# When four loads of token rows are issued, and which engine masks the last chunk, in a fused attention and mixture-of-experts layer

**Profile.** How to read it: one execution, slowest core, us unless ns; L and a number is a source line. 1 busy time by engine, 2 the same in 40 slices (tenths; PEclk the granted TensorE clock), 3 DMA queues, 4 the chain that set the end, 5 groups by cost and what they waited for, 6 DMA issues and landing times. The chain is left out here.

```text
span 978.3 us, 25174 instructions
## 1 busy us (share of the span) xinstructions
PE 926.0 (95%) x7588; PEld 729.7 (75%) x7594; DVE 697.6 (71%) x3195; ACT 531.6 (54%) x1248; POOL 511.0 (52%) x685
## 2 busy tenths in 40 slices
PE   4689999999999989999999889999999999999997
PEld 4356565666666666666666569999999999989996
DVE  5868989877878768887787835555555554568887
ACT  2573555555655546555665645555555555564442
POOL 9342443577777767767776725444444444431010
PEclk9699999999999999999999999999999999999999
DMA  9486463554555554443442042222222221248884
GB/s 246 123 255 212 172 214 116 141 150 133 159 154 143 145 145 132 131 135 116 134 139 85 19 114 67 66 64 67 66 67 64 66 67 53 76 154 218 234 224 132
DMA packets 139765, 127.12 MB, mean 130 GB/s; under 512 B 17338, under 2 KB 121908, under 8 KB 139636
## 3 DMA queue, kind: packets, MB, share of 16 engines
q1 hardware_dynamic: 116336, 68.94, 25.9%
q0 software_dynamic: 20592, 56.43, 18.4%
q10 hardware_dynamic: 2708, 0.15, 0.2%
HBM read 57.15 MB, written 42.60 MB: 102 GB/s over the span
## 5 line engine op out<-in xcount | busy, mean ns | idle before, releaser
L1464 DVE CUSTOM_DVE_ANT_0 att_masked_st<-att_m_ps,att_mask_st 128x128 bf16<-128x128 f32 (+1 forms) x1024 | 308.6, 352 | 82.7 <-PE att_m_ps L1046 38.2
L858 ACT ACTIVATE att_probs<-att_t_ps 128x512 f32<-128x512 f32 x384 | 229.5, 599 | 187.7 <-PE att_t_ps L1071 151.4
L1706 POOL DMA_INDIRECT y_scratch<-moe_y,moe_row_now x136 | 131.2, 965 | 153.8 <-DVE moe_y L1960 111.3
L666 POOL DMA_INDIRECT slot_x<-xs,att_slot_now x128 | 127.8, 998 | 71.6 <-PE att_t_ps L1071 39.2
L1954 DVE TENSOR_TENSOR moe_hidden<-moe_gate,moe_up_ps 128x352 f32<-128x352 f32 x136 | 70.9, 521 | 111.5 <-ACT moe_gate L1881 109.1
L1881 ACT ACTIVATE moe_gate<-moe_gate_ps 128x352 f32<-128x352 f32 x136 | 63.1, 464 | 97.1 <-PE moe_up_ps L1766 97.1
L1783 PE MATMUL moe_y_ps<-w_down,moe_hidden_t 128*128 (+1 forms) x816 | 114.0, 276 | 1.5 <-DVE moe_y L1960 1.2
L673 POOL TENSOR_SCALAR_AFFINE_SELECT att_probs<-att_probs 128x512 f32<-128x512 f32 x128 | 83.7, 663 | 41.4 <-PE att_t_ps L1069 22.9
L1783 PEld LDWEIGHTS moe_y_ps<-w_down,moe_hidden_t 128*128 128x128 f32 (+1 forms) x816 | 101.8, 191 | 3.0 <-issue 2.7
L1464 DVE DVE_READ_ACCUMULATOR2_ANT att_row_max<- 128x1 f32 x1024 | 84.3, 82 | 0.1
L1069 PE MATMUL att_t_ps<-att_odd_stack,att_k_stack 97*128 97x512 f32 x192 | 80.6, 422 | 3.5 <-DMA att_odd_stack<-att_neg_max 3.5
(11 more groups left out here) (269 smaller groups left out, 2097.7 us busy)
## 6 DMA issues: line engine op xcount, KB each, us to landing
att_k_stack<-att_qk_parts POOLq DMA_DIRECT2D x96, 128.0 KB
slot_x<-xs POOLq DMA_DIRECT2D x17, 516.0 KB, 3.6
xs<-slot_x SPq DMA_DIRECT2D x34, 258.0 KB, 2.9
xs<-xn_scratch SPq DMA_DIRECT2D x32, 256.0 KB
mlp_rows<-y_scratch POOLq DMA_DIRECT2D x16, 512.0 KB, 5.4
even_stack<-att_qk_parts SPq DMA_DIRECT2D x192, 32.0 KB
att_odd_stack<-att_qk_parts SPq DMA_DIRECT2D x192, 32.0 KB
first_words<-in_L_attn_hidden_states SPq DMA_DIRECT2D x8, 512.0 KB, 8.0
```

The costliest lines, as they stand in the source:

```text
L666: pool.indirect_dma_start(env["slot_x"][:], bass.IndirectOffsetOnAxis(ap=slot_now[c.parity][:, col:col + 1], axis=0), xs[c.parity][:, t, k ...
L858: act.activation(probs[:, m % PT, :], t_ps[m % 2][:], ACT.Exp).then_inc(exp_done, 1)
L1464: last = dve.tensor_tensor_reduce(out=masked_st[m % 2][:, part], in0=m_ps[m % 2][:, part], in1=mask_st[:, SEQ - width:], scale=1.0, scalar ...
L1706: pool.indirect_dma_start(env["y_dram"][:], bass.IndirectOffsetOnAxis(ap=row_now[q.parity][:, t:t + 1], axis=0), y[c.parity][:], None).the ...
```

**Timings so far.**

| what | value |
| --- | --- |
| median of 3 runs | 979.71 us (977.4 to 981.52) |
| the profiled execution's own time | 980.29 us |
| its span | 978.3 us |
| mean granted TensorE clock | 0.982 |
| TensorE matmul busy | 926.0 us, 95% |
| VectorE busy | 697.6 us, 71% |
| ScalarE busy | 531.6 us, 54% |
| GpSimd busy | 511.0 us, 52% |
| TensorE busy from 84 to 576 us (attention) | 476.68 of 492 us |

**Task.**

```python
xn = _layernorm(x)
# attention, per sequence and head
scores = einsum('bhse,bhte->bhst', Q, K) * scale
scores = where(causal, scores, -1e9)
attn = softmax(scores)
ctx = einsum('bhst,bhtd->bhsd', attn, V)
# experts: each token's row goes to its two best experts
logits = einsum('bsh,he->bse', xn, Wr)
topk_w, topk_idx = top_k(softmax(logits), 2)
out = x + attention_and_mlp(xn) + experts(xn, topk_w, topk_idx)
```

**Change tried.** The load of `xs` for chunk c stands in the step in which the last scatter of chunk c - 2 is issued. Its place in the step was worked out from that scatter's pair (`row`); in steps 3 to 10 it is now place 2, the end of the step, wherever the pair is 2 or later. Of the table's entries four differ: chunk 3 goes from (step 4, place 1) to (4, 2), chunk 4 from (5, 1) to (5, 2), chunk 8 from (8, 1) to (8, 2), chunk 9 from (9, 1) to (9, 2). In the last chunk the last four units of each sequence get the mask by an added matmul as well (8 matmuls of 512 columns), GpSimd's 8 selects there are gone, and the products with V wait for the exponential instead of the select.

```diff
@@ XS_AT
         for c in range(2, chunks):
             step, row = when(2 * TPC * (c - 1) - 1)
-            turn = (2 * row + 5) // 8
+            turn = 2 if 2 <= row and step < LATE + W_STEPS else (2 * row + 5) // 8
             XS_AT[step + turn // 3, turn % 3] = c
@@
+        def selected(c, u):
+
+            return u >= 2 * GROUPS and c.index < last_chunk
@@ gpsimd, step
-                        if 2 * pair % UNITS >= 2 * GROUPS:
+                        if selected(p, 2 * pair % UNITS):
                             keep_causal(p, 2 * pair)
                             keep_causal(p, 2 * pair + 1)
@@ tensor, score_unit
-                    last = pe.matmul(by_lane, keys, q[rows, g, lanes, queries], start=True, stop=(u >= 8), skip_group_check=True)
-                    if u < 8:
+                    last = pe.matmul(by_lane, keys, q[rows, g, lanes, queries], start=True, stop=selected(c, u), skip_group_check=True)
+                    if not selected(c, u):
                         last = pe.matmul(by_lane[:, :, 0:P], ident_b[:], mask_ts[:, lanes, :], start=False, stop=True, skip_group_check=True)
@@ tensor, probs_times_v
-                    if u < GROUPS:
+                    if not selected(c, 2 * u):
                         pe.wait_ge(exp_done, 2 * UNITS * c.index + 2 * (n + 1))
                     else:
                         pe.wait_ge(causal_done, GROUPS * (2 * c.index + b) + 2 * (u - GROUPS + 1))
```

**Predicted.** TensorE was taken to bound the kernel in attention. 979.7 less 2.8 (stall), 1.7 (low clock) and 0.5 (masks) gave 974.7 us, shaded to a forecast of 975.6 us; range 972.0 to 980.0 us.

**Effect.** Change in run time: -0.47%.

| what | before | after |
| --- | --- | --- |
| median | 979.47 us (19 runs) | 974.57 us (19 runs, 972.76 to 979.65) |
| ratio | 1 | 0.9953 (95% interval 0.9940 to 0.9966), 4.6 us |
| the profiled execution's own time, span | 980.29 us, 978.3 us | 975.54 us, 973.8 us |
| first expert matmul starts at | 573.47 us | 565.43 us |

The 4.6 us are the ratio's; the two medians lie 4.9 us apart.

What follows compares the result with a forecast made beforehand.

Steps and rivals of the forecast that it cites:

- The stall and where it comes from: Attention, chunk 9: TensorE idles 2.77 us for maxima queued behind chunk 8's load in SyncE's queue; moved, they land in about 3 us.
- The stall's size: Attention, chunk 9: 2.8 us of idle TensorE plus 1.7 us of low clock go; may be shorter in timed runs.
- The masks: Last chunk: eight mask matmuls cost 1.9 us, ended select waits and TensorE idle time return most; 0.5 us gain.
- The way to slower: GpSimd waits about 3 us at scatters, TensorE idles 2 us in four chunks, clock drops; about 984 us; slower by over 0.5%: 0.06.

**Why the prediction came true in the sum, and where a term of it failed.**

The prediction was 975.6 us (972.0 to 980.0), with 974.7 us as its plain sum: 4.5 us from the stall that one load causes, 0.5 us from the masks. The kernel takes 974.57 us, a ratio of 0.9953 (0.9940 to 0.9966) to the kernel before. The main cause of this outcome is double: the load of chunk 8 no longer goes out late in front of the maxima (moved alone, it brings 3.4 us, ratio 0.9965), and GpSimd's selects at attention's end are gone (the masks moved alone bring 2.6 us, ratio 0.9973). Their intervals reach from 1.9 to 4.9 us and from 0.9 to 4.5 us, so which of the two is the larger is not settled.

**The stall and where it comes from: right.** The step said that TensorE's wait of 2.77 us before chunk 9, and the low clock after it, come from the load of chunk 8 in SyncE's queue. With only that load moved the wait is gone, the granted clock is full where it was 0.84 and 0.82, and the traced stretch is 4.34 us shorter, against 2.8 + 1.7 predicted. The maxima go out 1.2 us earlier against the steps before them, as against "about 1 us", and land 2.9 us after their issue, as against "about 3 us".

What the prediction left open the runs filled in: SyncE's wait for the scatters alone makes no stall (kept without the bytes: none), 512 KB of copies alone make none (sent without the wait: none), both together do (1.13 us of wait). The queue's order tells why. The ten query stacks behind the load must wait for VectorE in any case, and either delay alone hides behind that wait. One after the other they do not: SyncE's wait ends only at about 347 us, and issuing the two transfers takes it another 1.8 to 2.0 us (1.0 us where they stand at the end of the step), so the stacks start 2.1 to 2.3 us late and the maxima right behind them.

The landings of the maxima, read from their semaphore in the traces, split the stall in two. In the six traces without it the maxima of chunk 9 are issued 15.0 us after those ahead of them and land 2.8 to 2.9 us after their issue. In the three traces with it they are issued 1.2, 1.2 and 1.6 us later, and land 5.4, 3.9 and 3.4 us after their issue. Some 1.0 us of the delay is absorbed, and the rest is TensorE's wait of 2.77, 1.27 and 1.13 us. So the later issue is much the same each time; what changes from one execution to the next is how long the small transfer takes to land among the late bytes and the stacks.

GpSimd's load of 528 KB of weights goes out at the same time. By the Trainium skill, "DMA: Bandwidth & Descriptors", section "Issuing engines are not separate DMA queues", DMAs issued by different engines run on the same 16 DMA engines and interleave. No run here moves that load, so its part in the slow landings is not shown.

**The stall's size: right for one execution, likely too large for the typical one.** The prediction took 4.5 us from one trace, and shaded it since the stall might be shorter elsewhere. In traces it was: those of the kernel before, of the masks moved alone, and of wait and copied bytes together take 33.88, 32.36 and 30.65 us from the maxima issued at 340 us to those at 374 us, against 29.54 us in all the others: 4.34, 2.82 and 1.11 us lost. The waits of 2.77 and 1.27 us are followed by a low clock that costs another 1.5 us or so (4.34 - 2.77, 2.82 - 1.27), the wait of 1.13 us by none. All four loads moved together are timed at 2.5 us (ratio 0.9974, 0.9959 to 0.9988; 1.2 to 4.0 us), which leaves out 4.5; chunk 8's alone is timed at 3.4, with an interval that holds it.

The Trainium skill, "TensorE: Matmul & The Clock Gate", "Part 1: The HAM clock gate", holds that the gate knows two levels, 1.2 and 2.4 GHz. By that a window at 0.66 or 0.84 is a mean over time at either level, and the trace agrees: from 363.5 to 366.5 us, inside the two windows of 0.84 and 0.82, the granted clock of the kernel before is 0.50, the lower level.

**The masks: the term that failed.** "I count 0.5 us of gain" was far too small: alone they bring 2.6 us (ratio 0.9973, 0.9954 to 0.9991), and 2.2 us in the trace. 1.0 us lies in the last chunk: with the whole change TensorE's waits for the selects and for the context before the last projection fall from 3.2 to 0.5 us, which leaves about 1.7 us as the price of the eight mask matmuls, near the 1.9 that was said. (The prediction's own row, four in 1.03 us, gives 0.26 us each and 2.1 us in all, and not 0.23 and 1.9.) It named two of the waits, 1.6 us, and not the others. The other 1.2 us of the gain it did not see at all. They are in the change from attention to the experts: GpSimd's first work in the next block comes 7.31 us after its last select in every trace that ends with one, and the other engines start with it. With four idle selects given back to GpSimd, on a tile that nobody reads, the distance from the last output projection to the first expert matmul rose from 2.96 to 4.87 us, and the kernel to 977.49 us. GpSimd, busy half the time, set the start of the next block although its last select, in the kernel before, ends at 565.4 us and TensorE's last matmul of attention at 570.9. The idle of 7.31 us stood in the trace of before; what GpSimd does in it is not shown.

**Two errors, one sum.** The loads gave rather less than said in the typical execution, the masks rather more. That the sum met the time to 1 us is owed to that, and that is luck.

**The way to slower did not come.** In the trace GpSimd never waited for a moved load in steps 3 to 10; the largest waits of the scatters there are for TensorE's scores. The steps that follow the moved loads of chunks 4 and 9 are as long as before. The load of chunk 3 brought 0.7 us, which the prediction had left out: that wait of TensorE near 240 us shows in four of the six traces with the load at its old place, and in none of the three with it moved.

**What stays open.** In the traces the first expert matmul comes 8.0 us earlier, of which 0.85 us arise before the changed part, and the span shrinks by 4.5. Most of the 3.5 us between them is the wait of 1.9 us near 815 us and the low clock behind it, which the execution profiled after has and the other eight have not. The two others with the masks moved take 404.6 and 405.4 us behind their first expert matmul, where the kernel before takes 404.8 and this execution 408.4, so I take it for spread between executions; that was not tried by itself.

**What to carry to other kernels.**

Ask of an in-order DMA queue not only what a wait in it delays, but what stands behind it: a wait and the issue of large transfers, each hidden alone behind another wait, can together push a small urgent transfer late and into the traffic of those bytes. At the end of a block look at every engine's last instruction, also at that of an engine that is idle half the time: it can set the start of the next block for all, even where its work ends first. And do not size a stall by one trace when its length hangs on a queue.

**What the runs showed of the hardware.**

GpSimd's last select in a block and its first work in the next are 7.31 us apart (7.31 or 7.32 in all seven traces that end with a select); ScalarE begins 0.1 us before it each time, after 1.88 us of idle time in the kernel before. After a wait of 1.13 us the granted clock stayed at 1.00; after one of 1.27 us it was 0.66 over the next window of 5 us, after 2.77 us 0.84 and 0.82 over two windows, and after 1.9 us near 815 us 0.50 from 817 to 820. A DMA of 16 KB landed 2.8 to 2.9 us after its issue in six executions, and 5.4, 3.9 and 3.4 us after it in the three where 512 KB and ten stacks had gone out late ahead of it.
